# Another order of the same instructions on four engines, from other durations and priorities

### Which function is being tuned?

```python
x = L0_attn_x                                    # 16 x 256 x 128
x = x + 0.5 * _L0_ffn_ref(_layernorm(x), ...)
x = x + _L0_attn_ref(_layernorm(x), ...)
x = x + 0.5 * _L0_ffn_ref(_layernorm(x), ...)

# _L0_ffn_ref: 8 experts of width 256, the best 2 by gate, and a shared one
scores = jax.nn.softmax(x @ gate_w, axis=-1)
topk_w, topk_idx = jax.lax.top_k(scores, K)
for e in range(E):
    hid = jax.nn.silu(x @ w_gate[e]) * (x @ w_up[e])
    y = y + w_per_expert[:, e:e + 1] * (hid @ w_down[e])
shared = jax.nn.silu(x @ ws_gate) * (x @ ws_up) @ ws_down

# _L0_attn_ref: 16 heads of 8, 4 key heads; rms norm and rotary on q and k, v gated
a1 = _causal_attn(q1, k1, v1, scale, mask)       # the two halves of each head
a2 = _causal_attn(q2, k2, v2, scale, mask)
y = jnp.concatenate([a1 - lp * a2, a1 + lp * a2], axis=-1)
return y @ Wo.T
```

### What was edited?

The kernel's steps, their needs and their code stay as they are. The priorities are now one number for each single step, and no longer one for each kind and stage. The durations are other numbers, the delays depend on both engines, two constants hold for late semaphores, and GpSimd's preparing steps are bound behind certain `power` steps in the model. Where several engines could pick at the same time, VectorE comes first.

```diff
-AHEAD = (42.62, -35.24, -226.65, -186.78, -280.42, 2609.9)
-NO_LEAD = (0,) * 6
-PREFER = {
...
+LEAD = {
+    "add_att": "-19648 -4385",
...
+    "values": "-11004 -11093",
...
 PARTS = {
-    "tensor": {"turn_x": ".29", "logits": ".44", "gate_proj": ".72",
-               "up_proj": ".72", "down_proj": ".95", "project": ".68", "turn_k": ".22", "turn_q": ".36",
...
+    "tensor": {"turn_x": ".26", "logits": ".45", "gate_proj": ".705",
+               "up_proj": ".705", "down_proj": ".896", "project": ".67", "turn_k": ".18", "turn_q": ".35",
...
-SIGNAL = {"tensor": 0.24, "vector": 0.14, "scalar": 0.16, "gpsimd": 0.11}
+LAG = {"tensor": {"vector": 0.2, "scalar": 0.2, "gpsimd": 0.2}, "vector": {"tensor": 0.3, "scalar": 0.14, "gpsimd": 0.17},
+       "scalar": {"tensor": 0.3, "vector": 0.115, "gpsimd": 0.07}, "gpsimd": {"tensor": 0.13, "vector": 0.055, "scalar": 0.1}}
+LATE = {"hidden": 0.1, "score_max": 0.1}
...
-CLEARED = {"q": (9.0, 20.0), "v": (9.0, 60.0), "k": (20.0, 30.0)}
...
-        engine_of[key], start_from[key], ahead[key] = engine, at, AHEAD[stage] + PREFER.get(name, NO_LEAD)[stage]
+        engine_of[key], start_from[key], ahead[key] = engine, at, next(leads[name])
...
+    for name, earlier in (("make_blocks", ("power", 0)), ("make_rotary", ("power", 1)), ("make_gain", ("power", 1)),
+                          ("make_lambda", ("power", BATCH + 1))):
+        needs[name,].append(earlier)
...
     def signal(j, k):
-        return SELF if engine_of[j] == engine_of[k] else SIGNAL[engine_of[j]]
+        if engine_of[j] == engine_of[k]:
+            return 0.0 if engine_of[j] == T else SELF
+        return LAG[engine_of[j]][engine_of[k]] + (LATE.get(k[0], 0.0) if engine_of[j] == T else 0.0)
...
-        for e in (G, T, S, V):
+        for e in (V, G, T, S):
```

More of the change, by code:

```diff
@@ L128 @@
 PARTS = {
-    "tensor": {"turn_x": ".29", "logits": ".44", "gate_proj": ".72",
-               "up_proj": ".72", "down_proj": ".95", "project": ".68", "turn_k": ".22", "turn_q": ".36",
-               "turn_m": ".33", "scores": ".25", "mix": ".25", "turn_v": ".45", "values": "1.49", "more_values": "1.49", "turn_o": ".37", "turn_ya": ".22", "out_proj": ".64"},
-    "scalar": {"load_table": ".2", "split_hi": ".52", "split_first_hi": ".29", "split_gate_hi": ".1", "split_att_hi": ".38",
[14 rows of a table removed]
-}
-SIGNAL = {"tensor": 0.24, "vector": 0.14, "scalar": 0.16, "gpsimd": 0.11}
+    "tensor": {"turn_x": ".26", "logits": ".45", "gate_proj": ".705",
+               "up_proj": ".705", "down_proj": ".896", "project": ".67", "turn_k": ".18", "turn_q": ".35",
+               "turn_m": ".24", "scores": ".232", "mix": ".238", "turn_v": ".36", "values": "1.43", "more_values": "1.43", "turn_o": ".4",
+               "turn_ya": ".2", "out_proj": ".66"},
+    "scalar": {"load_table": ".2", "split_hi": ".51", "split_first_hi": ".31", "split_gate_hi": ".1", "split_att_hi": ".38",
[14 rows of a table added]
+}
+LAG = {"tensor": {"vector": 0.2, "scalar": 0.2, "gpsimd": 0.2}, "vector": {"tensor": 0.3, "scalar": 0.14, "gpsimd": 0.17},
+       "scalar": {"tensor": 0.3, "vector": 0.115, "gpsimd": 0.07}, "gpsimd": {"tensor": 0.13, "vector": 0.055, "scalar": 0.1}}
+LATE = {"hidden": 0.1, "score_max": 0.1}
 SELF = 0.11
 TABLE_LOAD = 1.3
-CLEARED = {"q": (9.0, 20.0), "v": (9.0, 60.0), "k": (20.0, 30.0)}
-LOADED = {"x": (3.1, 8.8), "small": 5.4, "expert": (5.0, 6.0, 7.4, 9.8, 11.2, 12.6, 13.9, 15.3, 16.7, 17.8), "att": 19.0}
+LOADED = {"x": (3.1, 8.8), "small": 5.4, "expert": (5.0, 5.8, 7.1, 9.9, 11.4, 12.6, 14.0, 15.3, 16.7, 17.8), "att": 19.0}
 def plan():
@@ L161, in plan @@
     kinds = {}
-    stage = 0
+    leads = {name: map(int, values.split()) for name, values in LEAD.items()}
     def step(engine, name, *args, after=(), at=0.0, frees_bank=None):
         key = (name, *args)
-        engine_of[key], start_from[key], ahead[key] = engine, at, AHEAD[stage] + PREFER.get(name, NO_LEAD)[stage]
+        engine_of[key], start_from[key], ahead[key] = engine, at, next(leads[name])
         needs[key] = [k for k in after if k is not None]
@@ L177, in plan @@
     step(G, "make_ranks", at=0.8)
-    step(G, "make_blocks", at=CLEARED["q"][0])
-    step(G, "make_rotary", at=14.0)
-    step(G, "make_gain", at=14.0)
-    step(G, "make_lambda", at=60.0)
+    step(G, "make_blocks")
+    step(G, "make_rotary", at=LOADED["small"])
+    step(G, "make_gain", at=LOADED["small"])
+    step(G, "make_lambda", at=LOADED["small"])
     step(S, "load_table", after=[("make_ident",)])
@@ L280, in attention @@
         step(V, "add_att", b, after=[("out_proj", b)], frees_bank=("out_proj", b))
+    for name, earlier in (("make_blocks", ("power", 0)), ("make_rotary", ("power", 1)), ("make_gain", ("power", 1)),
+                          ("make_lambda", ("power", BATCH + 1))):
+        needs[name,].append(earlier)
     for f in range(BATCH):
-        stage = f
         norm(f, [], at=LOADED["x"][f])
@@ L287, in plan @@
     for b in range(BATCH):
-        step(G, "fill_q", b, after=[("normed", BATCH - 1), ("make_blocks",)], at=CLEARED["q"][b])
-        step(G, "clear_v", b, after=[("normed", BATCH - 1)], at=CLEARED["v"][b])
-    step(T, "turn_v", after=[("make_blocks",), ("make_ident",)], at=CLEARED["k"][0])
+        step(G, "fill_q", b, after=[("normed", BATCH - 1), ("make_blocks",)])
+        step(G, "clear_v", b, after=[("normed", BATCH - 1)])
+    step(T, "turn_v", after=[("make_blocks",), ("make_ident",)])
     for b in range(BATCH):
@@ L294, in plan @@
     for b in range(BATCH):
-        stage = BATCH + b
         norm(BATCH + b, [("collect", (b + 1) * NE - 1)])
@@ L298, in plan @@
     for f in range(BATCH, RUNS):
-        stage = BATCH + f
         norm(BATCH + f, [("add_att", f - BATCH)])
@@ L307, in parts_of @@
         if name == "collect" and ORDERS[0][k[1] % NE] == E:
-            found = [(0.34, "")]
+            found = [(0.35, "")]
         if name == "warm_up":
             found = [(WARM_MATMUL * WARM_UP[k[1]], "")]
+        if k == ("clear_v", 0):
+            found = [(0.59, "w"), (0.24, "b")] + found
         return found
@@ L356, in plan @@
                 found[e].append((max(free[e], shared_port_free(e, now[1][0][1])), now[0]))
-        unheld = [ends[frees[u]] + SIGNAL[engine_of[frees[u]]] if u else 0.0 for u in held_by if u is None or frees[u] in ends]
+        unheld = [ends[frees[u]] + LAG[engine_of[frees[u]]][T] if u else 0.0 for u in held_by if u is None or frees[u] in ends]
         for k, t in ready.items():
```

### What did one profiled run look like?

The page is one execution under the profiler, slowest core; times in us unless marked ns, Lnnn a source line. Parts: engine busy times, 40 slices in busy tenths (PEclk is TensorE's granted clock), DMA queues, the critical chain, the costliest instruction groups (busy, mean ns, idle before and its releaser), DMA issues.

```text
span 148.9 us, 3363 instructions; the slowest of 8 cores (148.8 to 149.4 us)
## 1 busy us (share of the span) xinstructions
PE 141.1 (95%) x1146; PEld 124.0 (83%) x1146; DVE 116.5 (78%) x383; ACT 80.5 (54%) x160; POOL 28.2 (19%) x101
## 2 busy tenths in 40 slices
PE   5999999899999997889999999999999999999992
PEld 4799999799999994565668586796699999999991
DVE  1378899987979999999909999619859896985473
ACT  4246779033431296599899997994333226312110
POOL 3788047002081007350100000200000020000000
PEclk9999999999999999999999999999999999999999
DMA  3799700000000000000000000000000000100001
GB/s 87 195 272 293 238 0 2 0 4 0 0 4 2 0 2 0 0 4 0 0 4 0 0 2 4 0 0 4 0 0 0 7 0 0 37 4 0 0 0 35
DMA packets 4144, 4.48 MB, mean 30 GB/s; under 512 B 544, under 2 KB 3104, under 8 KB 4128
## 3 DMA queue, kind: packets, MB, share of 16 engines
q1 hardware_dynamic: 4128, 4.27, 10.0%
HBM read 4.01 MB, written 0.26 MB: 29 GB/s over the span
## 4 chain that ended last, share of the span: by engine, by line
PE 75%; DVE 19%; issue 4%; POOL 0%; DVEq 0%; POOLq 0%
PE bank L1261 18%; PE bank L1205 10%; PE bank L1207 9%; PE bank L1206 9%; PE bank L1360 5%; DVE mx L1113 4%; PE bank L1201 4%; DVE hid L1008 3%; PE bank L1347 3%; PE bank L1343 3%; DVE x_sb L1027 3%; PE bank L1363 2%; PE bank L1344 2%; PE bank L1298 2%; PE bank L1330 1%
## 5 line engine op out<-in xcount | busy, mean ns | idle before, releaser
L1205 PE MATMUL bank<-x_hi,w_hi 128*128 128x256 f32 x144 | 43.4, 302 | 0.0
L1207 PE MATMUL bank<-x_lo,w_hi 128*128 128x256 f32 x144 | 40.3, 280 | 0.0
L1206 PE MATMUL bank<-x_hi,w_lo 128*128 128x256 f32 x144 | 40.3, 280 | 0.0
L1261 PE MATMUL bank<-w_raw,hid 128*128 128x128 f32 x288 | 37.4, 276 | 0.7 <-DVE x_sb L1027 0.7
L1261 PEld LDWEIGHTS bank<-w_raw,hid 128*128 128x128 f32 x288 | 34.7, 191 | 1.0 <-issue 0.9
L764 ACT ACTIVATE act_g<-bank 128x512 f32<-128x512 f32 x27 | 16.1, 602 | 29.2 <-PE bank L1207 28.8
L1008 DVE TENSOR_TENSOR hid<-act_g,bank 128x512 f32<-128x512 f32 x36 | 24.4, 680 | 6.4 <-PE bank L1207 5.2
L1113 DVE TENSOR_REDUCE mx<-bank 128x4 f32<-128x512 f32 (+1 forms) x40 | 25.7, 677 | 3.9 <-PE bank L1322 3.9
L1205 PEld LDWEIGHTS bank<-x_hi,w_hi 128*128 128x128 f32 x144 | 27.2, 189 | 1.2 <-issue 0.8
L1207 PEld LDWEIGHTS bank<-x_lo,w_hi 128*128 128x128 f32 x144 | 27.3, 190 | 0.0
L1206 PEld LDWEIGHTS bank<-x_hi,w_lo 128*128 128x128 f32 x144 | 27.2, 189 | 0.0
(11 more groups left out here) (155 smaller groups left out, 216.1 us busy)
## 6 DMA issues: line engine op xcount, KB each, us to landing
w_raw<-in_experts_dram SPq DMA_DIRECT2D x8, 256.0 KB, 6.3
w_raw<-in_experts_dram SPq DMA_DIRECT2D x11, 128.0 KB, 6.3
x_sb<-in_x_dram SPq DMA_DIRECT2D x2, 128.0 KB, 3.3
wa_raw<-in_att_w_dram SPq DMA_DIRECT2D x1, 176.0 KB, 6.1
out_dram<-x_sb SPq DMA_DIRECT2D x1, 128.0 KB, 3.7
out_dram<-x_sb SPq DMA_DIRECT2D x2, 64.0 KB, 1.6
small<-in_small_dram SPq DMA_DIRECT2D x1, 28.0 KB, 3.2
```

The lines of the kernel that those rows point to most:

```text
L1205: t_.matmul(o, a_hi, m_hi, start=start, stop=False)
L1206: t_.matmul(o, a_lo, m_hi, start=False, stop=False)
L1207: return t_.matmul(o, a_hi, m_lo, start=False, stop=stop)
L1261: ins = t_.matmul(down_of(c, j), hid[:, c % 3, tokens], w_raw[:, e, 2, h * P:(h + 1) * P], start=h == 0, stop=h == 1)
```

### What were the times without the change?

| what | value |
|---|---|
| device time, median of 3 runs | 151.86 us (151.5 to 152.17) |
| span of the page's core in the profiled execution | 148.9 us (cores 148.8 to 149.4) |
| the profiled execution's own device time | not recorded for this kernel |
| TensorE matmul (PE) busy | 141.1 us, 95% |
| VectorE (DVE) busy | 116.5 us, 78% |
| ScalarE (ACT) busy | 80.5 us, 54% |
| GpSimd (POOL) busy | 28.2 us, 19% |
| chain that ended last | PE 75%, DVE 19%, issue 4% |

### What was predicted before the run?

TensorE was taken to bound most of the kernel; half of 3.39 us visible idle won (1.7 us), less 0.3 us for new waits, gives 1.4 us: 151.86 to 150.4 us, range 148.5 to 152.8 us, 8 times in 10.

### Faster or slower?

Change in run time: -1.7%.

| | before | after |
|---|---|---|
| device time, median | 151.71 us (151.5 to 152.17, 4 runs) | 149.45 us (148.94 to 149.47, 4 runs) |
| ratio after to before | | 0.9828, 95% interval 0.98 to 0.9856 |
| spans of the eight cores, profiled execution | 148.8 to 149.4 us | 145.6 to 146.7 us |
| device time of that execution | not recorded | 149.47 us |
| PE / DVE / ACT / POOL busy | 141.1 / 116.5 / 80.5 / 28.2 us | 139.1 / 117.2 / 80.7 / 28.3 us |

The kernel became 1.7% faster by the recorded ratio, which compares executions in which no die ran slower than the other at a lower granted clock; the quotient of the two medians in the table, of four executions each, is 0.985 and lies within the interval. The work is the same: 1146 matmuls, 383 VectorE and 160 ScalarE instructions in both.

What follows compares the result with a forecast made beforehand.

Steps and rivals of the forecast that it cites:

- Direction and size: Whole kernel: 1.4 us net gain, to 150.4 us; chance of faster by over 0.5% 0.58, slower 0.23.
- The gap at 26 us would be won: Between 20 and 30 us: TensorE idle 1.03 us in one piece before a down projection awaiting VectorE's collects; better spread helps.
- Half of the 3.39 us of visible idle time is won, 1.7 us: TensorE's idle 1.03 us at 20 to 30 us, 1.31 and 1.05 us at 50 to 70 us; half won.
- some more was hidden: TensorE's pipelined matmuls look busy, so some idle time beyond the visible 3.39 us is hidden; no size given.
- A better spread of the score maxima between 50 and 70 us: 20 of 40 maxima, 13.0 us, load VectorE at 48 to 72 us; spreading maxima, norms and collects lets TensorE run on.
- The clock of 0.85 costs nothing: Between 50 and 70 us: clock probably a consequence, not a cost, since cores 1 and 5 both span 149.4 us.
- 0.3 us for new waits: No place named: 0.3 us lost in new small waits, taken off the 1.7 us won.
- The other side, a step placed ahead of what is not ready, near 153.8 us: Where TensorE never waits now, one early VectorE step brings two gaps like 1.03 us; nothing won at 50 to 70 us.

Runs made afterwards that it cites:

- the first group: Four kernels run together: new order then old, old then new, early normalisation alone, early clearing alone; 149.32, 150.99, 151.47, 151.44 us; kernel before 152.02 us.

### Why was the prediction right, and where it was not?

Main cause of the measured outcome: the order of the first 53 us, up to the first scores of attention. With the new order there and the old one behind it the kernel took 149.32 us, 0.9828 of the time of the kernel before, the same ratio as the whole change (149.45 us). What TensorE loses is counted here from the starts of its matmuls, as the time between two steps less the first one's undisturbed duration. By this count the whole change wins 3.05 us: 1.1 us between 10 and 30 us, 0.7 us between 30 us and the first scores, and 1.0 us in the 20 us behind them. With the old order behind 53 us 2.1 of the 3.05 us are left, so the order of the attention wins some more that the device times do not show. 0.44 us of the attention's part come from one clearing step of GpSimd, which moved to the start; moved alone it gave a ratio of 0.9956.

- **Direction and size.** Forecast were 150.4 us, 1.4 us less than before; measured 149.45 us, 2.26 us less. The interval of the ratio gives a gain of 2.2 to 3.0 us, so the forecast gain was too small. (151.86 - 1.4 is 150.46, and two more gaps of 1.03 us would give 153.9 and not 153.8 us; neither changes anything.)
- **The gap at 26 us would be won.** Right. It was 1.03 us on core 5 and 0.7 us on core 7, and after the change TensorE is busy for 10.00 of the 10 us. Its cause was not named in the prediction: GpSimd, started late by a late normalisation, ran from 20.5 to 25.2 us on top of the gate's small VectorE steps (0.57 against 0.17 us for one of them), and the next down projection had a bank that these steps had to free. With that normalisation alone moved, those steps fell to 0.17 us and the gap went, but only 0.35% of the time was won, because a new gap of 0.28 us came up. With the old order and other banks the gap went too, and TensorE lost as much elsewhere before the first scores.
- **Half of the 3.39 us of visible idle time is won, 1.7 us.** This is the term that was mis-sized. Of the visible idle time itself less was won, 0.9 us of 3.27 us on core 7 between 20 and 70 us. By the starts of the matmuls the kernel before lost 13.04 us, and 3.05 us of that were won: 1.1 us around the visible gap, 0.7 us in small waits between 30 and 53 us, where TensorE was shown busy for 20.00 of the 20 us up to 50 us, and 1.0 us in the attention. The prediction said that some more was hidden and gave it no price; that its time came near is in part luck. The Trainium skill, "Perfetto Trace Analysis", section "Identifying the Most-Contended Engine", says that matmul busy time is a poor measure of how near a kernel is to what the hardware allows; the trace agrees, with PE at 95% of the span both before and after 1.7% were won.
- **A better spread of the score maxima between 50 and 70 us.** Wrong. 20 of them stand between 48 and 72 us before and after (13.0 and 12.8 us), and VectorE is busy there for 9.79 and 9.91 of 10 us, before 9.62 and 9.97. What is shown to be won there is a VectorE step made shorter: the normalisation of 1.06 us for its two halves takes 0.60 us once GpSimd's memset no longer runs beside it, which gave 0.44 of the 1.0 us. The cause of the other 0.5 us was not isolated.
- **The clock of 0.85 costs nothing.** It held after the change and not quite before. Three cores of the kernel before (0, 5 and 6) had half the clock for 3.4 us in the attention. Against the full clock TensorE lost 6.79, 6.85 and 6.59 us there, on the five others 6.23 to 6.25 us, so that clock went with 0.4 to 0.6 us more loss. Core 1 spanned the same 149.4 us as core 5 because it had lost 1.0 us more before 10 us. After the change the cores with that clock lost 5.26 and 5.27 us and the others 5.24 to 5.31 us.
- **0.3 us for new waits.** There are some: in the attention core 7 has one of 0.5 us for a key buffer, `kb_open`, and one of 0.5 us for a bank that the maxima free, in place of several of 0.2 to 0.4 us in the old order. Their net effect is in the 1.0 us of the attention and was not separated.
- **The other side, a step placed ahead of what is not ready, near 153.8 us.** Not met by the change. When the old priorities were used with the new durations, new waits of 0.7 to 0.9 us did stand in TensorE's way, and the time was 1.0367 of the one before.

### What carries over to other kernels?

On a kernel whose first engine shows 95% busy, count the loss from the starts of its instructions and stretch by stretch; in the three stretches looked at the idle column had 3.4 us, where 13 us were lost in all. Count it against the full clock too: at the granted clock a stretch at half clock drops out of the sum. Look also at engines far from the bottleneck: GpSimd, busy for 19% of the span, lengthened small VectorE steps on which a stall or a full stretch hung, and two single moves that kept them apart were worth 0.35% and 0.44%. One of them had been held back by a handwritten earliest time of 60 us in the model; such constants deserve a second look. Priorities of a list scheduler (a planner that always takes the ready step of highest priority) belong to the durations they were found with: correct the one without the other and the order can get worse, here by 3.7%.

### What did the hardware show that was not expected?

GpSimd work beside a VectorE step can lengthen it. Beside GpSimd's casts a step of 128x16 with two inputs (`lost` and `rank_bar`) took 0.55 us instead of 0.17 us; steps with one input took 0.16 and 0.17 us beside the same casts. Beside a memset a 128x128 normalisation pair took 1.06 instead of 0.60 us. Score maxima, which read a PSUM bank, took 0.67 us beside GpSimd's copies as they do alone. GpSimd pays as well: the same four casts took 2.75 us, and 4.24 us when moved beside the weight splits. The Trainium skill, "GPSIMD Engine Reference", section "Specifications", says that GpSimd shares its SBUF interfaces with VectorE and contends with instructions in a two-port mode or with two SBUF inputs. For two inputs the trace agrees, with the numbers of the 128x16 steps; it does not show the mode in which the normalisation ran.

The granted clock was 0.81 from about 16 us on in two kernels, the one with the new order up to 29 us and the one with both single moves: for 6 to 7.5 us on one die and for 15 us on the other. Then it was 1.00 again though TensorE went on at 10.00 of 10 us. The Trainium skill, "TensorE: Matmul & The Clock Gate", section "Seeing it yourself", has a limit of 13/16 of the clock for a die under dense matmuls, which holds while the load lasts. The value agrees with the trace; the end does not. No core showed 0.81 as a level of its own in the profiled execution with the old priorities, run beside those two, or in any of the first group, or before and after the change.
